# Rows of q and k replicated on chip by 0/1 matmuls and strip masks, in place of a round trip through DRAM

**Profiler page.** One profiled execution on the slowest core, in us unless ns is written; L12 is line 12 of the kernel. 1 busy time (PEld: TensorE's weight loads), 2 busy tenths in 40 slices (PEclk: granted clock), 3 DMA queues, 4 the chain that ended last, 5 costly groups with the idle time before them and its releaser, 6 DMA issues.

```text
span 1045.1 us, 18137 instructions
## 1 busy us (share of the span) xinstructions
PE 835.9 (80%) x4780; PEld 541.6 (52%) x4780; DVE 737.4 (71%) x2127; ACT 653.0 (62%) x1158; POOL 121.9 (12%) x316
## 2 busy tenths in 40 slices
PE   3478778788689878988779887898789887888966
PEld 1354444455356545655456453565456554565545
DVE  2277546796577957788588965779577985868774
ACT  3367645576566747766577765667477766765553
POOL 5001000130010301111011300103011110101000
PEclk9989988999899988999899998999989999999988
DMA  6899999999899999999999999999999999999910
GB/s 137 272 353 332 312 336 329 334 308 332 287 327 322 331 336 296 340 340 309 330 324 337 342 335 288 322 323 333 336 304 338 351 312 345 330 326 357 339 39 21
DMA packets 93107, 320.53 MB, mean 307 GB/s; under 512 B 17776, under 2 KB 19440, under 8 KB 76656
## 3 DMA queue, kind: packets, MB, share of 16 engines
q1 hardware_dynamic: 90064, 319.16, 92.5%
q10 hardware_dynamic: 2976, 0.66, 0.3%
HBM read 165.88 MB, written 149.68 MB: 302 GB/s over the span
## 4 chain that ended last, share of the span: by engine, by line
DMA 29%; PE 27%; SPq 20%; issue 8%; DVE 7%; ACT 7%; ACTq 1%; DVEq 0%; POOL 0%
DMA q_rows<-q_split 18%; DMA raw<-raw 8%; PE act_ps L1130 8%; PE pv_ps L1148 6%; PE act_ps L1102 5%; SPq L444 5%; SPq L366 4%; SPq L379 4%; PE ac_ps L1114 3%; ACT raw L610 3%; SPq L420 2%; SPq L411 2%; DMA q_split<-split 2%; SPq L355 2%; DVE score L802 2%
## 5 line engine op out<-in xcount | busy, mean ns | idle before, releaser
L618 ACT ACTIVATE prob_t<-act_ps 128x512 f32<-128x512 f32 x512 | 288.1, 606 | 187.8 <-PE act_ps L1130 180.6
L812 DVE TENSOR_SCALAR score<-score,row_max 128x512 f32<-128x512 f32 x512 | 253.0, 514 | 191.9 <-PE ac_ps L1114 125.3
L1130 PE MATMUL act_ps<-ident,score 128*128 128x128 f32 x2048 | 316.3, 291 | 80.9 <-DVE score L812 67.9
L610 ACT ACTIVATE raw<-act_ps 128x512 f32<-128x512 f32 x512 | 271.4, 609 | 164.5 <-PE act_ps L1102 159.1
L1130 PEld LDWEIGHTS act_ps<-ident,score 128*128 128x128 f32 x2048 | 255.8, 149 | 193.0 <-issue 112.4
L802 DVE CUSTOM_DVE_ANT_0 score<-ac_ps,score 128x512 f32<-128x512 f32 x512 | 340.5, 683 | 10.6 <-DMA score<-raw 10.6
L1114 PE MATMUL ac_ps<-k_rows,q_rows 128*128 128x512 f32 x512 | 244.8, 506 | 23.7 <-DVE row_max L802 20.4
L1102 PE MATMUL act_ps<-pos_rows,q_rows 128*128 128x512 f32 x512 | 175.6, 447 | 70.3 <-DMA q_rows<-q_split 70.1
L1102 PEld LDWEIGHTS act_ps<-pos_rows,q_rows 128*128 128x128 f32 x512 | 95.8, 204 | 158.8 <-issue 81.9
L1148 PE MATMUL pv_ps<-prob_t,v_cols 128*32 128x512 f32 x1024 | 142.0, 630 | 0.8 <-ACT prob_t L618 0.8
L1114 PEld LDWEIGHTS ac_ps<-k_rows,q_rows 128*128 128x128 f32 x512 | 98.4, 202 | 56.7 <-DVE row_max L802 43.2
(11 more groups left out here) (108 smaller groups left out, 504.0 us busy)
## 6 DMA issues: line engine op xcount, KB each, us to landing
raw<-raw SPq DMA_DIRECT2D x256, 513.0 KB, 6.1
score<-raw SPq DMA_DIRECT2D x128, 1024.0 KB, 9.2
q_rows<-q_split SPq DMA_DIRECT2D x128, 128.0 KB, 7.6
q_split<-split SPq DMA_DIRECT2D x32, 256.0 KB, 4.3
k_rows<-k_split SPq DMA_DIRECT2D x256, 32.0 KB, 6.7
k_split<-split SPq DMA_DIRECT2D x16, 256.0 KB, 6.7
x_prep<-L_attn_x SPq DMA_DIRECT2D x8, 256.0 KB, 5.9
o_sum<-heads_out SPq DMA_DIRECT2D x128, 16.0 KB
```

The lines of the kernel that those rows point to most:

```text
L610: nc.scalar.activation(raw[:, k % 2, it, 1:ROW], act_ps[it][:], ACT.Copy).then_inc(raw_copied, 1)
L618: nc.scalar.activation(prob_t[:, prob_slot((k - LAG_EXP) % H), jt, :], act_ps[jt][:], ACT.Exp, scale=SCALE).then_inc(exp_done, 1)
L812: nc.vector.tensor_scalar(s, s, row_max[:, c:c + 1], None, ALU.subtract).then_inc(shifted_max, 1)
L1130: last = nc.tensor.transpose(act_ps[jt][:, it * P:(it + 1) * P], score[:, slot, it, jt * P:(jt + 1) * P], ident[:])
```

**Old kernel.**

- median of 3 runs: 1036.43 us (1033.56 to 1042.33)
- the profiled execution: 1046.92 us, span 1045.1 us, mean granted clock 0.936
- PE, DVE, ACT, POOL busy: 835.9, 737.4, 653.0, 121.9 us
- DMA: 320.53 MB, 93107 packets, 92.5% of the 16 engines' span
- DMA in the chain that ended last: 29% of the span

**Reference program.**

```python
xn = layernorm(layernorm(x)) * gamma + beta
q, k, val = (xn @ Wq + bq), (xn @ Wk + bk), (xn @ Wv + bv)   # each split into 16 heads of width 8
p  = pe @ Wpos                                               # sinusoidal encodings
AC = einsum('bihd,bjhd->bhij', q + u, k)
BD = relative_shift(einsum('bihd,jhd->bhij', q + v, p))
attn = softmax((AC + BD) / sqrt(128))
x = x + einsum('bhij,bjhd->bihd', attn, val).reshape(b, s, d) @ Wf + bf
h = gelu(layernorm(x) @ ternary(W_fc).T)
x = x + (layernorm(h) * ln_w + ln_b) @ ternary(W_proj).T
```

**Change tried.** The stores of split q and k, their loads per head, and the transfers of `heads_out` are gone. For a group of four heads, two accumulating fp32r matmuls with a 0/1 matrix (`replicate`) copy the rows of the high and of the low part to the rows of all four heads of the group at once, through `aux_ps`; this is done for q with u (`qc`), q with v (`qp`) and k, four groups each per batch. ScalarE copies each result to SBUF. GpSimd then multiplies `qp` and `k` by a column that is one in the strip of 32 rows of one head and zero elsewhere, once per head. The content scores take a shared `qc` of the group as the other operand, and the position scores a shared `pos_rows`. The group that a unit belongs to changes with it: the heads of a group are now strided. Heads and sums are picked out of `heads_out` by two pairs of fp32 matmuls, and VectorE copies the values' bank once for two groups. The four raw copies of ScalarE and its four exponentials keep their order; some copies of the projections change places between the raw copies and the end of the step. GpSimd's other work is spread over the steps.

```diff
+BANK_USES = [(0, "start", "rows", "qp1"), (0, "end", "rows", "k1"), (1, "start", "tern", "gamma"),
+             (1, "start", "vals", "v"), (1, "end", "rows", "qc1"), (2, "start", "rows", "qp2"), (2, "end", "rows", "qc2"),
+             (3, "start", "tail", "h0"), (4, "start", "tern", "fc_t"), (4, "start", "tail", "h1"), (4, "end", "rows", "k2"),
+             (5, "start", "tern", "proj_t"), (5, "start", "tail", "h2"), (5, "end", "rows", "qp3"),
+             (6, "start", "tail", "h3"), (6, "end", "post", "sums"), (7, "start", "tail", "proj"), (7, "end", "rows", "qc3"),
+             (8, "start", "prep", "xn_t"), (8, "end", "rows", "k3"), (9, "start", "prep", "q"),
+             (10, "start", "post", "heads"), (10, "end", "post", "attn_out"), (11, "start", "prep", "k"),
+             (12, "start", "post", "x2_t"), (12, "end", "prep", "qp0"), (13, "start", "post", "fc0"),
+             (13, "end", "post", "fc1"), (14, "start", "prep", "k0"), (14, "end", "post", "fc2"),
+             (15, "start", "prep", "qc0"), (15, "end", "post", "fc3")]
+PROLOGUE_USES = ["pos", "xn_t", "q", "k", "qp0", "pos0", "k0", "qc0", "v", "pos1", "pos2", "pos3"]
...
-        q_rows = sb("q_rows", [P, RING, S], F32R)
-        k_rows = sb("k_rows", [P, RING, S], F32R)
-        pos_rows = sb("pos_rows", [P, H, S], F32R)
+        split = sb("split", [P, 3, 2, S], F32R)
+        qp_group = sb("qp_group", [P, 2, S], F32R)
+        k_group = sb("k_group", [P, 2, S], F32R)
+        qc_rows = sb("qc_rows", [P, GROUPS, S], F32R)
+        qp_rows = sb("qp_rows", [P, GROUP, S], F32R)
+        k_rows = sb("k_rows", [P, GROUP, S], F32R)
+        pos_rows = sb("pos_rows", [P, GROUPS, S], F32R)
+        replicate = sb("replicate", [P, 4, GROUPS, GROUP, PRODUCTS, HD], F32R)
...
-            def store_split(b, kinds):
-
-                for kind in kinds:
-                    sp.wait_ge(split_lo, b * 3 + kind + 1)
-                    for part in range(2):
-                        row = (2 * kind + part) * HD
-                        rows = at(q_dram, b)[:, row:row + HD, :] if kind < 2 else at(k_dram, b)[:, :, part, :]
-                        sp.dma_start(rows, split[:, kind, part, :].bitcast(F32)
-                                     ).then_inc(q_stored if kind < 2 else k_stored, 16)
-
-            def load_q(b, k):
-
-                slot = k // 2 % RING
-                sp.wait_ge(q_stored, b * 64 + 64)
-                n = b * H + k
-                if not (isinstance(n, int) and n < 2 * RING):
-                    sp.wait_ge(content_done, (n - 2 * RING + 2) * T)
-                for i in range(2):
-                    sp.dma_start(q_rows[64 * i:64 * i + 64, slot, :].bitcast(F32),
-                                 at(q_dram, b)[k + i].unsqueeze(1).to_broadcast([4 * HD, 2, S])).then_inc(q_loaded[slot], 16)
-
-            def load_k(b, k):
-
-                slot = k % RING
-                if k == 0:
-                    sp.wait_ge(k_stored, b * 32 + 32)
-                n = b * H + k
-                if not (isinstance(n, int) and n < RING):
-                    sp.wait_ge(content_done, (n - RING + 1) * T)
-                for part in range(2):
-                    row = 64 * (k % 2) + 2 * HD * part
-                    sp.dma_start(k_rows[row:row + 2 * HD, slot, :].bitcast(F32),
-                                 at(k_dram, b)[k].rearrange("d r m -> (d r) m")).then_inc(k_loaded[slot], 16)
...
-                        dst, moved, first = ((o_sum, sums_moved, HD), (o_t, heads_moved, 0))[half]
-                        for i in range(GROUP):
-                            row = (gl * GROUP + i) * HD
-                            sp.dma_start(dst[row:row + HD, :], heads_out[32 * i + first:32 * i + first + HD, gl % 2, :]
-                                         ).then_inc(moved[gl % 2], 16)
...
+            def place_qp(b, k):
+
+                if k >= H:
+                    b, k = b + 1, k - H
+                if fixed(b) and b >= B:
+                    return
+                n = b * H + k
+                g = k // GROUP
+                if k % GROUP == 0:
+                    pool.wait_ge(aux_free, (bank_index(b, f"qp{g}") if g else bank_index(b - 1, "qp0")) + 1)
+                if not (fixed(n) and n < GROUP):
+                    pool.wait_ge(raw_done, n * T - (GROUP - 1) * T)
+                mine = strip[:, k % GROUP:k % GROUP + 1].to_broadcast([P, S])
+                nc.gpsimd.tensor_tensor(qp_rows[:, k % GROUP, :], qp_group[:, g % 2, :].bitcast(F32), mine, ALU.mult).then_inc(qp_placed, 1)
+
+            def place_k(b, k):
+                n = unit(b, k)
+                if n is None:
+                    return
+                g = k // GROUP
+                if k % GROUP == 0:
+                    pool.wait_ge(aux_free, (bank_index(b, f"k{g}") if g else bank_index(b - 1, "k0")) + 1)
+                if not (fixed(n) and n < GROUP):
+                    pool.wait_ge(content_done, n * T - (GROUP - 1) * T)
+                mine = strip[:, k % GROUP:k % GROUP + 1].to_broadcast([P, S])
+                nc.gpsimd.tensor_tensor(k_rows[:, k % GROUP, :], k_group[:, g % 2, :].bitcast(F32), mine, ALU.mult).then_inc(k_placed, 1)
...
+            def side(b, k):
+                if has_tail(b) and newton_body(b) and k == 2:
                     inverse_std(2, hid_newton, hid_var, first_of(2, b - 2), b - 2)
-                if has_units(b) and has_post(b):
+                if has_units(b) and has_post(b) and k == 6:
                     v_columns(b)
                 if has_prep(b):
-                    inverse_std(0, prep_newton, prep_var, first_of(0, b + 1), b)
+                    if k == 7:
+                        inverse_std(0, prep_newton, prep_var, first_of(0, b + 1), b)
+                    if k == 10:
+                        lo_part(b + 1, 1)
+                    if k == 11:
+                        lo_part(b + 1, 0)
+                    if k == 12:
+                        lo_part(b + 1, 2)
                 if has_post(b):
-                    if fixed(b) and b == 1:
-                        pool.wait_ge(post_w_loaded, N_POST_W * 16)
-                    pool.wait_ge(post_x_loaded, (b - 1) * 16 + 16)
-                    nc.gpsimd.tensor_tensor(x_of(b - 1)[:], x_of(b - 1)[:], bf_all[:].unsqueeze(1).to_broadcast([P, T, D]),
-                                            ALU.add).then_inc(x_biased, 1)
-                if has_prep(b):
-                    lo_parts(b + 1, (0, 1))
-                if has_post(b) and newton_body(b):
-                    inverse_std(1, post_newton, post_var, first_of(1, b - 1), b - 1)
-                if has_prep(b):
-                    lo_parts(b + 1, (2,))
+                    if k == 9:
+                        if fixed(b) and b == 1:
+                            pool.wait_ge(post_w_loaded, N_POST_W * 16)
+                        pool.wait_ge(post_x_loaded, (b - 1) * 16 + 16)
+                        nc.gpsimd.tensor_tensor(x_of(b - 1)[:], x_of(b - 1)[:], bf_all[:].unsqueeze(1).to_broadcast([P, T, D]),
+                                                ALU.add).then_inc(x_biased, 1)
+                    if newton_body(b) and k == 11:
+                        inverse_std(1, post_newton, post_var, first_of(1, b - 1), b - 1)
+
+            def body(b):
+                for k, o in steps(b):
+                    side(b, o)
+                    if has_units(b):
+                        place_k(b, k)
+                        place_qp(b, k + 2)
...
+            def take_rows(b, use):
+
+                kind, g = use[:-1], int(use[-1])
+                body = b if g else b - 1
+                act.wait_ge(aux_filled, bank_index(body, use) + 1)
+                first = fixed(b) and b == 0
+                if kind == "qp":
+                    dst = qp_group[:, g % 2, :]
+                    if not (first and g < 2):
+                        act.wait_ge(qp_placed, b * H + (g - 1) * GROUP)
+                elif kind == "k":
+                    dst = k_group[:, g % 2, :]
+                    if not (first and g < 2):
+                        act.wait_ge(k_placed, b * H + (g - 1) * GROUP)
+                else:
+                    dst = qc_rows[:, g, :]
+                    if not first:
+                        act.wait_ge(content_done, b * (H * T) + (g + 1 - GROUPS) * (GROUP * T))
+                nc.scalar.activation(dst, aux_ps[:], ACT.Copy).then_inc(aux_free, 1)
...
             def in_middle(b, k):
-                if has_prep(b) and k == 10:
-                    prep_split(b + 1, "q", 1, bqv_c)
+                if has_units(b) and k in (0, 2):
+                    take_rows(b, "qp1" if k == 0 else "qp2")
+                if has_prep(b):
+                    if k == 8:
+                        prep_xn_t(b + 1)
+                    if k == 9:
+                        prep_split(b + 1, "q", 0, bqu_c, last=False)
+                    if k == 11:
+                        prep_split(b + 1, "k", 2, bk_c)
+                    if k in (14, 15):
```

(157 more changed lines are left out.)

139 lines of the change are left out of this document (47 added, 92 removed).

**Predicted.** The DMA, VectorE and TensorE were put between 104 and 113 us a batch and the batch at 115 us, 5 less than before; 8 x 5 = 40 us off 1036 gave 996 us, range 955 to 1040.

**Outcome.** Change in run time: +6.9%.

The changed kernel takes 1111.12 us (median of 4 runs, 1101.95 to 1115.2) against 1035.24 us before: a ratio of 1.0692 with an interval of 1.0638 to 1.0746, 76 us or 7% slower. The profiled execution has a span of 1113.0 us against 1045.1; the one of the kernel before is the slowest of its runs, so the two traces differ by 68 us only. The granted clock doesn't explain the loss: it was 0.954 in the profiled execution after and 0.936 before.

The account below looks back on a forecast made before the run.

Parts of the forecast that it names:

- The step that failed: Per batch: DMA floor near 104 us, VectorE 107, TensorE near 113, in a chain handing tiles around; taken as 115 us.
- The start and the end: Prologue: loses its round trip of the encodings and gains setup, about even; no term for the end.
- What would be removed: Middle of the kernel: about 43 of 320.5 MB of transfers go, 17 us less per batch at 324 GB/s.
- The extra work of TensorE and ScalarE: Per batch: 24 row matmuls and four fp32 picks, 11 to 18 us on TensorE; 12 copies, 7 us on ScalarE.
- VectorE held up by GpSimd: Per batch: beside GpSimd's products, 64 subtractions of the maximum lose 0.3 us on average, about 17 us; VectorE reaches 107.
- The rival named in advance: Half of VectorE's subtractions lose up to 1 us; VectorE bounds at 122 us a batch, kernel 1052 us; slower: 0.14.

**Why the prediction was wrong.**

The forecast was 996 us, 40 us faster; the kernel takes 1111 us, 76 us slower than before. The main cause is the claims of one PSUM bank. The change adds 12 fills of replicated rows and two of picked heads and sums per batch to a bank that already had 15 uses, nine of them at ends of steps, and at many of these places the last user has not yet copied the bank out. TensorE and ScalarE work in fixed orders, so they stand still there with the next unit's matmuls and copies behind. With the 12 row fills alone added to the kernel before, it took 1101.34 us, 67 us more; with their matmuls and copies alone, without the claims, 1048.41 us, 17 us more. The difference, about 50 us, is put down to the waiting. GpSimd's products, one for q and one for k of each unit, come second by this measure: 16 us when added alone to the kernel before.

- **The step that failed.** The forecast put TensorE near 113 us a batch, the transfers near 104 and VectorE at 107, allowed 2 us for the handing around of tiles, and took 115 us per batch. That allowance left out the claims of the shared bank. In the first two batches, which have no tail of the feed-forward part, it held: 109 and 115 us. In the next five, where the tail uses the bank too, they took 130 to 135 us. In 250 to 900 us TensorE waited 63.3 us for the last user of the bank to copy it out, 13 us a batch; in the same stretch of the kernel before it had no such wait. These 13 us are not a price that can be added to any sum: with the products cut to 8 columns the waits were all still there, and the kernel took 1063.07 us.
- **The start and the end.** The forecast called the start about even and had no term for the end. The first read-back of the scratch was issued at 49.9 us, 10.6 us later than before, and the last batch with the drain took 178.3 us, 20 us more. The projections, the position rows and the first replicated rows, 12 uses, pass through the one bank at the start, where the kernel before has five. With the row fills alone added to the kernel before, the start moved by 1.3 us and the end by 6.4; what makes up the rest was not run.
- **What would be removed was right; what it would give is open.** The forecast took out 43 MB of transfers, and 277 MB remained as said. It read a DMA share of 98% as a floor that falls with the bytes, 17 us per batch. The share didn't fall in that way: in the loop the rate dropped from 324 to 254 GB/s, by 22%, while the share dropped only from 0.98 to 0.87, by 11%, and with the four copies moved and the products narrow, on the same 277 MB, it stood at 0.95 with 291 GB/s. A read-back of the scratch still took 8.3 us to land, 9.2 before. The Trainium skill, in Perfetto Trace Analysis, Identifying the Most-Contended Engine, calls occupancy a misleading measure for the 16 DMA engines and tells the reader to take HBM utilization instead. The trace agrees: a share of 0.87 goes with 254 GB/s here and 0.98 with 324 there. What the removed bytes give by themselves was not run. If the fills and the products added alone simply multiply, 1.0681 x 1.016 = 1.085, the rest of the change, the bytes among it, gives back 1.6%, about 17 us in all; this is a rough estimate, as the intervals of the three ratios alone leave 0.4 to 2.8%.
- **The extra work of TensorE and ScalarE was sized about right.** The forecast had 11 to 18 us a batch on TensorE. The row matmuls took 11 us a batch and the picks 4. TensorE's busy time as a whole rose by 71 us over 8 batches, 9 a batch, as its other matmuls took less than before. ScalarE's rose by 6 a batch, forecast 7. The work of the row fills alone cost 17 us in time, 2 a batch.
- **VectorE held up by GpSimd: right mechanism, sized too large.** The forecast had 64 subtractions that lose 0.3 us each and made 17 us a batch of it (the product is 19). The mean rose by 0.11 us, from 514 to 626 ns, 7 us a batch. In the kernel before most of that fell into idle time and cost 16 us in all. In the changed kernel it costs more: with the products cut to 8 columns it took 1063.07 us, with full products on zeros 1099.74. The Trainium skill, in SBUF — State Buffer, SBUF: two separate sides, says of the ports that VectorE and GpSimd share: "The shared pair is an exclusive lock, not a bandwidth split". The trace agrees: in the kernel before a pair of subtractions took 1.91 us around a GpSimd operation, ending 0.27 us after it, and 0.88 without.
- **The rival named in advance**, VectorE as the bound at 122 us a batch, is not what happened. VectorE is busy 89 of 120 us in the loop, as before.

The two causes are not additive, and their order depends on where one starts. Added alone to the kernel before, the row fills cost 67 us and the products 16. Taken out of the changed kernel it looks otherwise: the products cut to 8 columns gave back 48 us (the run with full products on zeros shows that some 44 of them are GpSimd's time), while copying the bank out earlier at four places (the hidden transposes, the values, the last feed-forward copy and the second residual) gave back only 25 us, since TensorE then waited for VectorE (47.2 us in 650, 16.2 without the edit). Both together gave back 89 us and made the kernel faster than before, 1021.75 us. No run took away all claims of the change, nor was it tried what the picks of heads and sums, the copies that changed places and the removed transfers do alone; how the 76 us divide stays open.

**What to carry to other kernels.**

Before work is added to a buffer that several engines share, list its uses in order and, for each new claim, when the last user lets go; a fill at the end of a step, behind a consumer that comes last on its engine, stops an engine with a fixed order even when all engines have room by their busy times. To size a suspected cost, put it alone into the old kernel, and put its work without its waits in as well: here 67 against 17 us. Then take it out of the new kernel too: the products were worth 16 us one way and 48 the other. Time the start and the end of the kernel apart from the batches: here they lost 31 us. The busy share of the DMA engines need not shrink with the bytes.

**What the runs showed of the hardware.**

- The DMA engines were busy longer for each byte when there were fewer bytes to move: a share of 0.87 went with 254 GB/s, where 0.98 went with 324, 13% more busy time per byte.
- A GpSimd product of 128x512 took 1047 to 1151 ns, less than the 1.29 us of the subtraction of the same shape that the forecast used; one of 8 columns took 207 to 222 ns in 300 to 900 us.
- At the loop's jump VectorE stands idle for about 5.5 us with no wait that the profile shows. From the timeline of the changed kernel:

```profile
525.01 0.69 DVE L869 COPY hid<-aux_ps 128x512 f32<-128x512 f32 x1 [5.50 <-issue]
...
525.75 0.80 PE L1071 MATMUL aux_ps<-split,replicate 128*128 128x512 f32 x1 [3.53 <-DVE hid L869]
```

The kernel before has the same idle time (5.55 us at 512.1 us). Through the new fill at the start of step 0, which needs the bank that this copy frees, TensorE now waits 3.53 us for it. Moving the copy ahead of the jump alone, with the values' copy, won nothing (1116.48 us). What VectorE does in these 5.5 us is not shown.
